# Graph mixing and a top-2 expert layer on one core: raw weights loaded two per step, first slot plan made from 16 batches, gathers three slots ahead, late table entries sent from a rolled loop

**Profiler page.** One profiled execution on the slowest core, in us unless ns is written; L12 is line 12 of the kernel. 1 busy time (PEld: TensorE's weight loads), 2 busy tenths in 40 slices (PEclk: granted clock), 3 DMA queues, 4 the chain that ended last, 5 costly groups with the idle time before them and its releaser, 6 DMA issues.

```text
span 990.6 us, 21001 instructions
## 1 busy us (share of the span) xinstructions
PE 914.3 (92%) x5826; PEld 810.2 (82%) x5827; DVE 492.8 (50%) x1507; ACT 435.8 (44%) x975; POOL 538.4 (54%) x455
## 2 busy tenths in 40 slices
PE   6999999998639989998999999999999999999994
PEld 6999898887627777777788888888888888888884
DVE  4898888888563433333333433344333343334431
ACT  3667565665353333333334344343344334334332
POOL 2215677676645656666555555555555555555552
PEclk9999999999779999999999999999999999999998
DMA  5455879784452444444433333333333333333332
GB/s 171 128 172 127 148 143 143 148 151 99 106 107 34 48 49 44 49 49 45 53 51 59 53 53 53 53 53 53 55 58 56 51 55 53 53 53 54 55 56 27
DMA packets 67160, 76.01 MB, mean 77 GB/s; under 512 B 11293, under 2 KB 58526, under 8 KB 67104
## 3 DMA queue, kind: packets, MB, share of 16 engines
q0 software_dynamic: 30480, 35.69, 25.3%
q1 hardware_dynamic: 36624, 39.61, 18.3%
HBM read 39.87 MB, written 35.40 MB: 76 GB/s over the span
## 4 chain that ended last, share of the span: by engine, by line
PE 53%; DMA 8%; issue 5%; POOL 3%; ACT 1%; DVE 0%; POOLq 0%
PE bank_r L1262 17%; PE bank_x L1262 14%; PE bank_g L1262 14%; DMA xg<-tokens,kept 7%; PE bank_v L1405 5%; PE bank_v L1388 3%; POOL table L580 2%; DMA out<-y,kept 1%; POOL out L612 1%; ACT y L800 1%; POOL xg L602 0%; POOL by_slot L591 0%; ACT L702 0%; DVE w_lo L835 0%; POOLq L75 0%
## 5 line engine op out<-in xcount | busy, mean ns | idle before, releaser
L612 POOL DMA_INDIRECT out<-y,kept x135 | 214.9, 1592 | 269.0 <-ACT y L800 169.3
L1225 DVE TENSOR_TENSOR ht_lo<-bank_v,ht_hi 128x512 fp32r<-128x512 f32 x135 | 93.3, 691 | 220.8 <-ACT ht_hi L772 220.8
L1229 DVE TENSOR_TENSOR h<-bank_g,h 128x512 f32<-128x512 f32 x135 | 93.3, 691 | 181.8 <-PE bank_g L1262 181.3
L1262 PE MATMUL bank_r<-w_hi,ht_hi 128*128 x540 | 164.6, 305 | 12.7 <-issue 5.7
L602 POOL DMA_INDIRECT xg<-tokens,kept x135 | 133.6, 990 | 43.1 <-issue 38.0
L1262 PE MATMUL bank_r<-w_hi,ht_lo 128*128 x540 | 153.2, 284 | 0.0
L1262 PE MATMUL bank_r<-w_lo,ht_hi 128*128 x540 | 153.2, 284 | 0.0
L580 POOL DMA_INDIRECT table<-kept,kept x128 | 127.4, 996 | 38.8 <-issue 37.3
L800 ACT ACTIVATE y<-bank_r,kept 128x256 f32<-128x256 f32 x135 | 64.0, 474 | 178.8 <-DMA out<-y,kept 98.5
L776 ACT ACTIVATE h<-bank_x 128x512 f32<-128x512 f32 x135 | 80.7, 598 | 95.4 <-PE bank_x L1262 95.4
L1262 PEld LDWEIGHTS bank_r<-w_hi,ht_hi 128*128 128x128 f32 x540 | 103.4, 191 | 18.2 <-issue 18.0
(11 more groups left out here) (161 smaller groups left out, 1868.5 us busy)
## 6 DMA issues: line engine op xcount, KB each, us to landing
x_in<-in_x SPq DMA_DIRECT2D x32, 256.0 KB, 6.6
up_raw<-in_w SPq DMA_DIRECT2D x16, 512.0 KB, 6.9
out<-x SPq DMA_DIRECT2D x32, 256.0 KB, 6.7
tokens<-xn SPq DMA_DIRECT2D x32, 256.0 KB
w_raw<-in_w SPq DMA_DIRECT2D x8, 512.0 KB, 7.4
xg<-tokens,kept POOLq DMA_INDIRECT x135, 2.8
out<-y,kept POOLq DMA_INDIRECT x135
table<-kept,kept POOLq DMA_INDIRECT x128, 6.1
```

Source lines behind the costliest of these rows:

```text
L612: pool.indirect_dma_start(out[:, :], bass.IndirectOffsetOnAxis(scatter_id[:, s.place(4):s.place(4) + 1], 0), y[:, q, :], None, compute_op= ...
L1225: dve.tensor_tensor(ht_lo[:, :, :], ht_ps, ht_hi[:, :, :], ALU.subtract).then_inc(htlo_ready, 1)
L1229: dve.tensor_tensor(h[:, :], up3_ps[:, :], h[:, :], ALU.mult).then_inc(h_ready, 1)
L1262: mm = pe.matmul(out_ps, left[a], right[b], start=(first_k and i == 0), stop=(last_k and i == 2))
```

**Old kernel.**

| what | value |
|---|---|
| median of 3 runs | 991.59 us (988.23 to 993.78) |
| the profiled execution | 992.36 us, span 990.6 us |
| TensorE busy | 914.3 us, 92% of the span |
| VectorE, ScalarE, GpSimd busy | 50%, 44%, 54% |
| TensorE busy in 250 to 275 us, in 275 to 300 us | 16.66 us, 7.70 us |
| granted clock there | 0.80, 0.69 |
| TensorE's waits in 100 to 250 us: for `rel`, for `kept` (the free rows of the routing) ahead of the norm matmul, for `sq_sum` | 4.7, 4.1, 1.6 us |
| DMA share in 25 to 50, 50 to 75, 100 to 150 us | 0.41, 0.62, 0.83 |

**Reference program.**

```python
def _L0_gnn_ref(neuron_states, adjacency, Wq, Wk, Wv):
    q = jnp.einsum('bnd,ed->bne', neuron_states, Wq)
    k = jnp.einsum('bnd,ed->bne', neuron_states, Wk)
    v = jnp.einsum('bnd,ed->bne', neuron_states, Wv)
    rel = jnp.einsum('bnd,bmd->bnm', q, k)
    rel = adjacency.T[None, :, :] * rel
    rel = rel / jnp.linalg.norm(rel, axis=2, keepdims=True)
    return jnp.einsum('bnm,bmd->bnd', rel, v)

def _L0_ffn_ref(x, Wg, bg, W1, W3, W2):
    xt = x.reshape(-1, D)
    logits = xt @ Wg + bg
    top_vals, top_idx = jax.lax.top_k(logits, TOP_K)          # TOP_K = 2 of 8 experts
    top_probs = jax.nn.softmax(top_vals, axis=-1)
    gate_w = jnp.zeros((T, E)).at[jnp.arange(T)[:, None], top_idx].add(top_probs)
    def body(y, expert):
        w1, w3, w2, g = expert
        h = jax.nn.silu(xt @ w1) * (xt @ w3)
        return (y + g[:, None] * (h @ w2), None)
    y, _ = jax.lax.scan(body, jnp.zeros_like(xt), (W1, W3, W2, gate_w.T))
    return y.reshape(B, S, D)

x = x + _L0_gnn_ref(_layernorm(x), adj, L0_gnn_Wq, L0_gnn_Wk, L0_gnn_Wv)
x = x + _L0_ffn_ref(_layernorm(x), Wg, bg, W1, W3, W2)
```

**Patch.**

- The raw up weights and the first three down weights, 19 loads of 512 KB, are issued two per step from the start, and not as the splitting comes to them. The splitting keeps its place.
- The first plan of slots uses 16 batches in place of 20 (57 sure slots, 78 later). Its names are fetched in step 27 and taken up by TensorE in step 29. The norm matmul's output moves to another PSUM bank, and waits ahead of it go.
- GpSimd issues the gather of slot s+3 ahead of the add of slot s-1; before it was that of slot s+2. The gather of slot 2 stands ahead of the last power and of the entries of the last step.
- The 32 late entries are sent in slot steps 4 to 35. VectorE first copies each row number and entry to small buffers, at an address from a register, so that steps 8 to 35 can be a rolled loop of 4 steps.
- At the start the first batch's transpose and split stand ahead of the gate weights' centering; ScalarE makes group 6's entries ahead of slot step 0; the parts of the second plan stand in other slot steps.

```diff
-def steps(eng, first, last, rolled_first, rolled_last, unroll, body):
-    for k in range(first, rolled_first):
-        body(Index(k))
-    count = (rolled_last - rolled_first + 1) // unroll
-    with eng.Fori(0, count) as i:
-        for u in range(unroll):
-            body(Index(rolled_first + u, i, unroll))
-    for k in range(rolled_first + count * unroll, last + 1):
-        body(Index(k))
+def slot_steps(eng, segments, body):
+
+    for first, last, rolled, late in segments:
+        if rolled:
+            with eng.Fori(0, (last - first + 1) // UNROLL) as i:
+                for u in range(UNROLL):
+                    body(Index(first + u, i, UNROLL), late)
+        else:
+            for k in range(first, last + 1):
+                body(Index(k), late)
...
-    EARLY = 5
+    EARLY = 4
     EARLY_BATCHES = EARLY * GROUP
     SA = -(-(TOP_K * EARLY_BATCHES * NODES - EXPERTS * (P - 1)) // P)
     SB = SLOTS - SA
+    STORED = GROUPS - 2
...
-        norm_ps = bank_s[:, 0:NT]
+        norm_ps = bank_m[:, 512 + 320:512 + 320 + NT]
...
-        LATE_FIRST = 1
-        LATE = (GROUPS - EARLY - 1) * GT * TOP_K
+
+        LATE_FIRST, LATE = 4, (GROUPS - STORED) * GT * TOP_K
         NAME_B = LATE_FIRST + LATE + 2
-        HEAD = NAME_B + 3
-        E_ROLL = (HEAD, HEAD + (SLOTS - 3 - HEAD) // UNROLL * UNROLL - 1)
-        assert NAME_B + 6 < SA
+        MAIN = NAME_B + 5
+        MAIN_LAST = MAIN + (SLOTS - 4 - MAIN) // UNROLL * UNROLL - 1
+        SEGMENTS = ((0, LATE_FIRST - 1, False, False), (LATE_FIRST, LATE_FIRST + 3, False, True),
+                    (LATE_FIRST + 4, LATE_FIRST + LATE - 1, True, True),
+                    (LATE_FIRST + LATE, MAIN - 1, False, False), (MAIN, MAIN_LAST, True, False),
+                    (MAIN_LAST + 1, SLOTS, False, False))
+        assert LATE % UNROLL == 0 and MAIN + 3 < SA and MAIN_LAST + 4 < SLOTS
 
         def expert_steps(eng, body):
-            steps(eng, 0, SLOTS, *E_ROLL, UNROLL, body)
+            slot_steps(eng, SEGMENTS, body)
...
-                while loaded < loads and pieces_until(k + 3) >= loaded * PER_LOAD - 1:
-                    load_raw(loaded)
-                    loaded += 1
+                for n in range(loaded, min(loads, loaded + 2)):
+                    load_raw(n)
+                loaded = min(loads, loaded + 2)
...
+            def store_late(s):
+                q = s.place(4)
+                wait(pool, late_ready, (s - LATE_FIRST).value(2, 2))
+                hold(pool, held_pool)
+                pool.indirect_dma_start(table[:, :], bass.IndirectOffsetOnAxis(late_row[:, q:q + 1], 0),
+                                        late_entry[:, q], None).then_inc(late_stored, 16)
...
+            def powers(k):
+                wait(pool, normsq_ready, min(BATCHES, k - 1))
+                wait(pool, var_ready, k + 1)
+                pool.tensor_tensor(pow_out[:, k % 2], pow_in[:, k % 2], half[:, :], ALU.pow).then_inc(pow_ready, 1)
+
+            def store_group(k, part):
                 g, j = divmod(k - ROUTE - GROUP, GROUP)
-                storing = 0 <= g <= EARLY
                 each = GT * TOP_K // GROUP
-                if storing:
-                    for i in range(each // 2):
+                if 0 <= g < STORED:
+                    for i in range(part * each // 2, (part + 1) * each // 2):
                         store_entry(g, j * each + i)
+
+            for k in range(LAST_STEP):
+                store_group(k, 0)
                 if k == 0:
                     pool.wait_ge(iotas_made, 7)
                     pool.wait_ge(consts_made, 7)
-                wait(pool, normsq_ready, min(BATCHES, k - 1))
-                wait(pool, var_ready, k + 1)
-                pool.tensor_tensor(pow_out[:, k % 2], pow_in[:, k % 2], half[:, :], ALU.pow).then_inc(pow_ready, 1)
-                if storing:
-                    for i in range(each // 2, each):
-                        store_entry(g, j * each + i)
-                if k == LAST_STEP - 3:
+                powers(k)
+                store_group(k, 1)
+                if k == ROUTE + EARLY * GROUP + 4:
                     name_slots(SA, 0, range(EARLY))
                 if k == LAST_STEP - 2:
                     for q in range(2):
@@ -639,24 +664,26 @@
                     pool.wait_ge(g_done, BATCHES)
                     gather(Index(0))
                     gather(Index(1))
-
-            def expert_step(s):
-                if s.is_step(0):
-                    pool.wait_ge(byslot_done, 1)
-                    pool.iota(slot_free[:, :], [[1, SLOTS]], base=0, channel_multiplier=0,
-                              allow_small_or_imprecise_dtypes=True).then_inc(slotfree_made, 1)
-                if (s + 2).within(SLOTS):
-                    gather(s + 2)
+            gather(Index(2))
+            powers(LAST_STEP)
+            store_group(LAST_STEP, 0)
+            store_group(LAST_STEP, 1)
+            pool.wait_ge(byslot_done, 1)
+            pool.iota(slot_free[:, :], [[1, SLOTS]], base=0, channel_multiplier=0,
+                      allow_small_or_imprecise_dtypes=True).then_inc(slotfree_made, 1)
+
+            def expert_step(s, late):
+                if (s + 3).within(SLOTS):
+                    gather(s + 3)
                 if (s - 1).within(SLOTS):
                     add(s - 1)
-                if s.i is None and 0 <= s.base - LATE_FIRST < LATE:
-                    g, i = divmod(s.base - LATE_FIRST, GT * TOP_K)
-                    store_entry(EARLY + 1 + g, i)
+                if late:
+                    store_late(s)
                 if s.is_step(NAME_B):
                     for q in range(2):
                         pool.wait_ge(xn2_stored[q], BATCHES // 2 * 16)
                         pool.wait_ge(x1_stored[q], BATCHES // 2 * 16)
-                    name_slots(SB, 1, range(EARLY, GROUPS))
+                    name_slots(SB, 1, range(EARLY, STORED))
...
+            def late_no(s):
+                i = s - LATE_FIRST
+                dve.tensor_copy(late_row[:, s.place(4):s.place(4) + 1], row_flat[:, bass.ds(i.value(), 1)]) \
+                    .then_inc(late_ready, 1)
+                dve.tensor_copy(late_entry[:, s.place(4)], entry_flat[:, bass.ds(i.value(2), 2)]) \
+                    .then_inc(late_ready, 1)
+
+            def expert_step(s, late):
                 d = s - 1
                 if d.within(SLOTS):
                     wait(dve, hthi_ready, d.value(1, 1))
@@ -1228,12 +1266,16 @@
                     wait(dve, silu_ready, s.value(1, 1))
                     dve.tensor_tensor(h[:, :], up3_ps[:, :], h[:, :], ALU.mult).then_inc(h_ready, 1)
                 wait(dve, y_added, (s - 3).value(16))
+                if late:
+                    wait(dve, late_stored, (s - LATE_FIRST - 3).value(16))
                 if (s + 1).within(SLOTS):
                     transposed(s + 1)
-                if (s + 3).within(SLOTS):
-                    gather_no(s + 3)
+                if (s + 4).within(SLOTS):
+                    gather_no(s + 4)
                 if s.within(SLOTS):
                     scatter_no(s)
+                if late:
+                    late_no(s)
                 if s.is_step(0):
                     logits(LAST_STEP)
                     for n in range(5):
@@ -1248,8 +1290,19 @@
                         route(last, 3, n)
                     split_down(SPLIT + 3)
                     split_down(SPLIT + 4)
-                if s.i is None and 0 <= s.base - 3 < 6:
-                    plan_second(s.base - 3)
+                if s.is_step(2):
+                    plan_second(0)
+                    plan_second(1)
+                if s.is_step(3):
+                    plan_second(2)
+                    plan_second(3)
+                    dve.wait_ge(gate_ready, TOP_K * GROUPS)
+                    dve.wait_ge(id_ready, GROUPS)
+                    dve.wait_ge(rowu_ready, GROUPS)
+                if s.is_step(LATE_FIRST + LATE):
+                    plan_second(4)
+                if s.is_step(LATE_FIRST + LATE + 1):
+                    plan_second(5)
...
-            def prefix(g, batches):
-                wait(pe, normsq_ready, batches)
+            def prefix(g):
+                if g == EARLY + 1:
+                    pe.wait_ge(ids_ready, 1)
+                    pe.wait_ge(gates_ready, 1)
...
             transpose_batch(0)
+            pe.wait_ge(gate_w_loaded, 16)
+            for c in range(DC):
+                pe.matmul(v_ps[:, c, DX:DV], ident[:, :], wg_sb[:, c, :], start=True, stop=False)
+                for e in range(DC):
+                    mm = pe.matmul(v_ps[:, c, DX:DV], neg_part[:, :], wg_sb[:, e, :], start=False, stop=(e == DC - 1))
+            mm.then_inc(wgc_done, 1)
             pe.wait_ge(wv_ready, DC)
...
                     wait(pe, sqsum_ready, m + 1)
                     wait(pe, normsq_ready, m)
-                    if j == GROUP - 1 and 0 <= g < GROUPS - 2:
```

(88 more changed lines are left out.)

**Predicted.** The prediction took TensorE, busy 92% of the span, to bound the kernel. Passage 12, late slots 19, batches and start 5 sum to 36 us, giving 956 us, between 942 and 974 us.

**Outcome.** Faster: a run takes 4.1% less time than it did.

| | before | after |
|---|---|---|
| median | 992.68 us (988.23 to 993.88, 4 runs) | 950.8 us (950.13 to 953.16, 4 runs) |
| ratio | | 0.959, 95% interval 0.9555 to 0.9626 |
| span of the profiled execution | 990.6 us | 948.4 us |
| TensorE busy | 914.3 us, 92% | 900.9 us, 95% |

The kernel became 4.1% faster, 41.9 us by the medians. 956 us had been forecast, with a range of 942 to 974.

A forecast was written before the change was run, and what follows sets the result against it.

The forecast's parts named there:

- the passage from the batches to the slots: Between batches and slots: TensorE's waits for slot names, slot 2's gather and down weights shrink, 12 us gained in all.
- the slots with late entries: Over 34 slots that also write late entries, one slot more of gather lead hides the landing: 19 us, at most 24.
- the batches and the start: The batches lose a 4.1 us wait for the routing's free rows and the start gains about 1 us; 5 us in the sum.
- copies by register and a shared queue: In the late slots, these may keep some of the up to 24 us, so 19 us were counted.
- GpSimd, with 4.5 us of work in a 4.84 us slot: In late slots, GpSimd's add, table entry and gather sum to 4.5 us, less than 4.84, so GpSimd doesn't bound them.
- the slower way that it named: GpSimd's entry stretches late slots to 6.5 us; 32 slots lose 30 us, kernel about 1005 us; slower at 0.04.
- the 6.5 us wait for the slot names: In the passage, the names get two steps (about 14 us) to land, so TensorE's whole 6.5 us wait goes.
- the chain of the last group's routing and the last down weights: At the passage's end, this chain ends the wait once slot 2's gather leaves early; it moves forward by perhaps 5 us.
- the wait for the routing's free rows: In the batches, TensorE's 4.1 us wait for these rows goes.
- early loads wouldn't reach TensorE: In the batches, early loads fill a DMA share of 0.41 to 0.62 further, without reaching TensorE.
- The start: At the kernel's start, a gain of about 1 us.

**Why the prediction was right in its sum, and where two of its steps missed.**

956 us had been forecast, 36 us of gain, and the kernel gained 41.9. That the sum came so close is partly luck: the passage from the batches to the slots had been put 5.6 us too high, the slots with late entries 5.3 us too low, the batches and the start 2.6 us too low, and 3.3 us behind slot 35 hadn't been named.

**The main cause of the 42 us is the gathers' lead.** Before, GpSimd issued the gather of slot s+2 after the late entry of step s-1; it landed 3.9 us later in the middle of the 35 cases and 5.1 us at most, too late for its transpose in about half of them: TensorE's matmuls waited 16 times for a gather in 310 to 500 us, 11.5 us in all, and after the change never. This is the chain that ended last in the kernel before, in a late slot (start, us, what):

```profile
306.14 0.48 ACT y L800
...
307.76 0.37 POOL out L612
308.13 1.57 issue
309.70 0.98 POOL table L580
310.68 0.30 issue
310.99 4.59 DMA xg<-tokens,kept
315.58 0.04 issue
315.62 0.44 PE bank_v L1388 x2
316.06 0.37 issue
316.43 1.75 PE bank_r L1262 x12
318.18 0.02 issue
318.20 0.48 ACT y L800
```

It is a loop: the result of one slot, its add, the table entry and the next gather on GpSimd, 4.59 us to landing, the transpose, the down product, and again a result, in 12.06 us for two slots (11.3 in the mean of slots 0 to 35), where TensorE alone needs 2 x 4.84 = 9.7. With a lead of three slots the loop has three slots' time, 3 x 4.84 = 14.5 us, and the chain in the kernel after is TensorE alone:

```profile
320.72 1.44 PE bank_r L1315 x12
322.15 0.44 PE bank_v L1454 x4
322.59 1.39 PE bank_x L1315 x6
323.98 1.36 PE bank_g L1315 x6
325.35 0.22 PE bank_v L1437 x2
325.56 1.44 PE bank_r L1315 x12
```

The slots 0 to 35 went from 197.7 to 173.4 us. With the lead alone in the old kernel they took 176.9 us and the kernel 968.1 us (0.9763 of before); with the lead taken out of the new kernel, rolled loop and all else kept, they took 197.0 us and the kernel 985.5 us (0.9923). So 20.9 to 23.6 of the 24.3 us are the lead's own. The prediction named this mechanism and counted 19 us of at most 24; the stretch gained 24.3. What it held back, for copies by register and a shared queue, wasn't needed. It was also right that GpSimd, with 4.5 us of work in a 4.84 us slot, wouldn't become the limit; the slower way that it named, a late slot of 6.5 us, didn't come, as such a slot took 4.8.

**The gather's landing time.** The Trainium skill (DMA: Bandwidth & Descriptors, section "Anatomy of one DMA — SWDGE (gpsimd) path") gives about 2.0 us fixed and the bytes at 436 GB/s for a DMA from GpSimd; by that, as an estimate, a 128 KB gather would land after 2.3 us. The traces show 2.8 us at the least and 3.9 in the middle in these slots, with an add and a table entry issued ahead of it. What a lead has to cover is the measured landing, which reached 5.1 us.

**The passage from batches to slots was put at 12 us and brought 6.4: this step missed.** It counted the 6.5 us wait for the slot names in full, and 5 us by which the chain of the last group's routing and the last down weights would move forward once the gather of slot 2 left early. That chain goes from the last batch's x1 through its normalized rows, their store, the last group's routing, the last entries and the split of the last down weights, whose memory the batch part uses until then. The first add starts 5.8 us after the start of the last split, before the change, after it, and in five of the six variants. From step 31 to that x1 took 23.5 us before and 19.1 after, and from x1 to the last split 23.4 and 21.4: 4.4 and 2.0 us, which make up the 6.4.

The wait for names stands ahead of x1, but not all of it reached the end. With the names fetched in step 31 and taken up in 32 again, 5.2 us of wait came back, x1 started 3.7 us later after step 31 and the first add 3.1, and the kernel's time couldn't be told from the changed one (0.9582 against 0.959). The gather of slot 2 had run beside the chain: with the lead taken back the passage was 1.9 us longer. The chain after, on VectorE, with the last split's wait on ScalarE:

```profile
261.02 0.88 DVE L1234 SCALAR_TENSOR_TENSOR x<-bank_m,packed,x_in 128x264 f32<-128x264 f32 x2
...
282.39 1.22 DVE L862 TENSOR_TENSOR w_lo<-w_raw,w_hi 128x1024 fp32r<-128x1024 f32 x1 [1.50 <-ACT w_hi L709]
```

Two landings stretch it. They are the store of the last rows, which SyncE issued at 268.96 us, and the table entries of group 5, whose buffer the last group's entries reuse. From ScalarE's timeline after:

```profile
278.02 1.04 ACT L709 CAST w_hi<-w_raw 128x1024 fp32r<-128x1024 f32 x1 [5.70 <-DMA tokens<-xn]
279.46 0.21 ACT L724 COPY kept<-kept 128x16 f32<-128x16 f32 x1 [0.39 <-DMA table<-kept,kept]
```

The prediction had named that chain and still took 5 us from it, where it became 2.0 us shorter. When TensorE's wait for all down weights was put two slots later, the kernel took 947.7 us (0.954), the passage 4.3 us less, and the first add came 1.2 us behind the last split in place of 5.8. So the chain did set the end of the passage; the gathers no longer did.

**The batches gained 5.4 us between steps 1 and 31, where 4.1 had been counted, but for another reason: this step missed too.** The prediction gave the gain to the wait for the routing's free rows, which goes with the norm matmul's move to another bank, and said that early loads wouldn't reach TensorE. The early loads alone, with bank and wait as before, made the old kernel 0.9955 of its time (0.9931 to 0.9979, 4.5 us by the medians) and gained 5.9 us over the same steps in its profiled execution, and the waits for the routing and for `sq_sum` vanished from the trace. In the eight profiled executions of the two kernels and their variants, the five with early loads took 222.8 to 224.8 us for these steps, and the three with loads as before 226.5, 228.9 and 233.6.

The path runs through ScalarE, which waited for the store of normalized rows. Its waits of this kind in 100 to 250 us of the kernel before, and the queue of SyncE's DMAs in the same stretch (packets, MB, share of 16 engines):

```profile
ACT xn L689 <- DMA tokens<-xn: 10.8, 4, 3.4
```

```profile
q1 hardware_dynamic: 19271, 20.70, 75.7%
```

In the kernel after ScalarE has no such wait there, with the raw loads put back it has 12.5 us of it again, and the queue carries less in the kernel after:

```profile
q1 hardware_dynamic: 15841, 15.28, 58.8%
```

Before, ten of the 512 KB loads were issued in 100 to 240 us, where GpSimd also writes 16 table entries per group and the row stores have to land; after, one was. The Trainium skill (DMA: Bandwidth & Descriptors, section "Issuing engines are not separate DMA queues") says that DMAs of all issuing engines run on the same 16 DMA engines and interleave. For GpSimd's table entries beside SyncE's loads the traces agree only in part: with the same 72 or so entries in 100 to 240 us, an entry's median landing was 8.3 us before and 8.6 with the raw loads put back, against 6.3 to 7.0 in the five executions with early loads, but 6.0 in the one with the lead alone, which has the old loads. So slower entries don't carry the effect. What all eight agree on is ScalarE's wait for the row store: 10.8 to 12.5 us in the three with the old loads, at most 1.4 in the five with early ones. Why a store lands later beside the loads wasn't taken apart.

The new bank wasn't tried alone. In the one trace that has it beside the old loads the wait for the free rows is gone, but 4.7 us are waited for `sq_sum` instead, and the steps took 233.6 us, no less than before. With the raw loads put back in the changed kernel the time was 956.1 us (0.9585, 0.9524 to 0.9645), which the runs can't tell from 0.959.

**The start** gained 2.2 us where 1 had been counted. In four other profiled executions with the same starting code step 1 came 0.1, 0.2, 2.8 and 3.0 us later than in the changed kernel's, so no figure for it holds.

**Behind slot 35** another 3.3 us were gained that the prediction hadn't named. With the lead alone in the old kernel, or the early loads alone, these slots took as long as before (481.1 and 481.2 us against 481.2); in the changed kernel 478.0, and 482.7 with the lead taken out of it. So in these traces the gain comes only with the lead and another part of the change together. With the lead alone TensorE waited 2.3 us for the names of the second plan, and the granted clock was 0.83 in the 10 us from the add of slot 35 on; the changed kernel has no such wait there and a clock of 1.00. Which part of the change does it wasn't taken apart.

**What to carry to other kernels.**

Read a buffer's lead from the chain: if gather, landing, use and the next gather close a loop that is longer than the compute of the steps it spans, one step more of lead can take the difference out, as it did here without more buffers or faster instructions. A sum of waits in a passage can overstate its gain, here 12 us for 6.4; measure the longest chain from the last input of one part to the first need of the next, and count only what shortens that. Bulk loads belong in a stretch in which few other transfers have someone waiting for them, even if nobody waits for the loads themselves.

**What the runs showed of the hardware.**

The rolled late loop, whose addresses come from registers and which adds two small copies on VectorE per slot, cost TensorE nothing: 40.00 of 40 us busy at 320 to 360 us. A GpSimd instruction that issues an accumulating scatter of 128 rows takes 1.6 us, a gather or a 128-entry table write 1.0 us, rolled or not. A 256 KB store of normalized rows landed 6.4 to 12.7 us after its issue in 100 to 240 us of the kernel after, beside the table entries, and 8.2 to 15.5 us with the 512 KB loads in the same stretch (the old kernel with the lead alone).
